# Local attention layers: one pair of PSUM banks for scores, six banks for the rest, new orders on every engine

## The edit

The scores get one pair of banks, 6 and 7, for all four head pairs of a sequence, and all other products share banks 0 to 5. The orders of the parts on TensorE, ScalarE, VectorE and GpSimd are new, with new lists of users. ScalarE's pipeline becomes one step shorter in its numbering (5 for 6), GpSimd's too (2 for 3). The shifted tokens of the second sequence are loaded ahead of the wait for the global part's end and of the weight loads, and `load_x` skips that sequence.

```diff
-    X_AT, OUT_AT, H3_AT, DOWN_AT = 3, 2, 1, 2
-    QK_AT = ((1, 0, 1, 3), (3, 2, 3, 0))
-    TQ_AT, TK_AT, V_AT = (2, 2, 1, 2), (0, 0, 1, 3), (1, 2, 1, 0)
-    S_AT, PT_AT, W_AT = (4, 6, 4, 6), ((0, 3, 2, 2), (2, 0, 3, 1)), (3, 0, 3, 2)
-    GATE_AT, VALUE_AT = (1, 0, 3), (1, 2, 0)
+    X_AT, OUT_AT, H3_AT, DOWN_AT = 0, 2, 1, 5
+    QK_AT = ((2, 3, 3, 0), (0, 4, 4, 4))
+    TQ_AT, TK_AT, V_AT = (5, 4, 2, 1), (2, 3, 3, 5), (3, 1, 0, 1)
+    S_AT, PT_AT, W_AT = (6, 6, 6, 6), ((5, 3, 5, 4), (4, 3, 2, 5)), (1, 0, 2, 4)
+    GATE_AT, VALUE_AT = (2, 1, 2), (0, 1, 0)
...
         def load_x(n):
-            if is_first(n):
+            if isinstance(n, int) and n <= 1:
                 return
             wait_apart(sp, x_written, n + 1, passed_sp)
...
+        wait_apart(sp, xT_ready, 1, passed_sp)
+        shift_tokens(sp, x_slot, seq_tiles(work, 1), x_loaded)
         wait_apart(sp, y_taken, STEPS, passed_sp)
...
```

TensorE's order before, from the first scores of a step to the last:

```diff
...
-            scores(at(s, 1), 0, ((at(s, 2), exp_done, 4, 3),))
-            scores(at(s, 1), 1, ((at(s, 2), exp_done, 4, 4),))
-            project_out(at(s, 2), layer_at(s, 2, l), 0, ((at(s, 0), rope_done[1], 4, 2), (at(s, 1), cq_taken, 4, 4), (at(s, 4), gated_done, 3, 2),))
-            project_qk(at(s, 0), 3, 1, ((at(s, 0), rope_done[0], 4, 2),))
-            project_qk(at(s, 0), 3, 0, ((at(s, 0), rope_done[1], 4, 3),))
-            scores(at(s, 1), 2, ((at(s, 1), exp_done, 4, 1),))
-            turn_normed(at(s, 3), ((at(s, 0), rope_done[0], 4, 3), (at(s, 1), ck_taken, 4, 3), (at(s, 4), gated_done, 3, 1),))
-            turn_half(at(s, 1), 0, 0, ((at(s, 0), rope_done[1], 4, 4), (at(s, 4), gated_done, 3, 3),))
-            turn_half(at(s, 1), 0, 1, ((at(s, 2), mid_done, 1, 1), (at(s, 0), rope_done[1], 4, 2),))
-            scores(at(s, 1), 3, ((at(s, 1), exp_done, 4, 2),))
...
```

TensorE's whole step after (lines without a sign stood in the step before too):

```diff
+            turn_half(at(s, 2), 0, 0, ((at(s, 5), x_written, 1, NB + 1), (at(s, 2), ck_taken, 4, 4),))
+            up_gate(at(s, 4), 0, ((at(s, 3), mid_done, 1, 1), (at(s, 5), gelu_done, 3, 3),))
+            up_gate(at(s, 4), 1, ((at(s, 2), cq_taken, 4, 4), (at(s, 4), h3_split, 1, 1),))
+            turn_half(at(s, 2), 1, 1, ((at(s, 1), rope_done[0], 4, 3), (at(s, 2), ck_taken, 4, 3),))
+            up_value(at(s, 4), 0, ((at(s, 1), rope_done[0], 4, 4), (at(s, 2), v_taken, 4, 3), (at(s, 3), z_taken, 4, 2), (at(s, 5), gated_done, 3, 3),))
+            scores(at(s, 2), 3, ((at(s, 2), exp_done, 4, 3),))
+            up_gate(at(s, 4), 2, ((at(s, 4), gelu_done, 3, 1),))
+            turn_half(at(s, 2), 1, 0, ((at(s, 2), ptB_taken, 4, 2),))
+            up_value(at(s, 4), 1, ((at(s, 4), gelu_done, 3, 2),))
+            turn_half(at(s, 2), 2, 1, ((at(s, 4), gelu_done, 3, 3), (at(s, 3), mid_done, 1, 1), (at(s, 1), rope_done[0], 4, 1),))
+            up_value(at(s, 4), 2, ((at(s, 4), gated_done, 3, 1),))
+            turn_half(at(s, 2), 2, 0, ((at(s, 2), ptA_taken, 4, 1),))
+            project_v(at(s, 1), 0, ((at(s, 2), ptA_taken, 4, 2), (at(s, 1), rope_done[0], 4, 3),))
+            weigh_v(at(s, 2), 0, ((at(s, 4), gated_done, 3, 2), (at(s, 2), cq_taken, 4, 4),))
+            weigh_v(at(s, 2), 1, ((at(s, 4), gated_done, 3, 3), (at(s, 1), rope_done[0], 4, 4),))
             weigh_v(at(s, 2), 2, ((at(s, 2), ptB_taken, 4, 3),))
+            project_v(at(s, 1), 1, ((at(s, 2), z_taken, 4, 1),))
+            turn_half(at(s, 2), 3, 0, ((at(s, 1), rope_done[1], 4, 4), (at(s, 2), ptB_taken, 4, 1),))
+            turn_half(at(s, 2), 3, 1, ((at(s, 2), ptA_taken, 4, 3),))
+            project_v(at(s, 1), 2, ((at(s, 2), z_taken, 4, 2), (at(s, 1), rope_done[0], 4, 4),))
             weigh_v(at(s, 2), 3, ((at(s, 2), ptA_taken, 4, 4),))
+            turn_k(at(s, 1), 0, ((at(s, 2), z_taken, 4, 3), (at(s, 1), rope_done[0], 4, 1),))
+            turn_q(at(s, 1), 0, ((at(s, 2), ptB_taken, 4, 4),))
+            turn_k(at(s, 1), 1, ((at(s, 1), v_taken, 4, 1),))
+            project_v(at(s, 1), 3, ((at(s, 1), v_taken, 4, 2),))
+            turn_x(at(s, 0), ((at(s, 1), v_taken, 4, 3),))
+            turn_q(at(s, 1), 1, ((at(s, 2), z_taken, 4, 4), (at(s, 1), rope_done[1], 4, 4),))
+            turn_q(at(s, 1), 2, ((at(s, 1), ck_taken, 4, 1),))
+            turn_normed(at(s, 3), ((at(s, 1), v_taken, 4, 4), (at(s, 2), z_taken, 4, 1), (at(s, 4), gated_done, 3, 2),))
+            turn_k(at(s, 1), 2, ((at(s, 1), ck_taken, 4, 2),))
+            project_qk(at(s, 0), 0, 1, ((at(s, 0), hT_low, 1, 1),))
+            project_qk(at(s, 0), 1, 1, ((at(s, 1), cq_taken, 4, 2),))
+            project_qk(at(s, 0), 0, 0, ((at(s, 1), cq_taken, 4, 3),))
+            turn_k(at(s, 1), 3, ((at(s, 1), cq_taken, 4, 1),))
+            turn_q(at(s, 1), 3, ((at(s, 3), h3_split, 1, 1), (at(s, 1), v_taken, 4, 4),))
+            project_qk(at(s, 0), 1, 0, ((at(s, 1), ck_taken, 4, 3),))
+            scores(at(s, 1), 0, ((at(s, 2), exp_done, 4, 4),))
+            down(at(s, 4), layer_at(s, 4, l), 0, ((at(s, 1), ck_taken, 4, 4), (at(s, 2), ptB_taken, 4, 4), (at(s, 5), x_written, 1, NB + 1),))
+            down(at(s, 4), layer_at(s, 4, l), 1, ())
+            project_out(at(s, 2), layer_at(s, 2, l), 0, ((at(s, 0), rope_done[0], 4, 1), (at(s, 1), cq_taken, 4, 3), (at(s, 2), z_taken, 4, 3),))
             project_out(at(s, 2), layer_at(s, 2, l), 1, ())
+            project_qk(at(s, 0), 2, 1, ((at(s, 0), rope_done[1], 4, 2),))
+            project_qk(at(s, 0), 2, 0, ((at(s, 0), rope_done[0], 4, 2),))
+            scores(at(s, 1), 1, ((at(s, 1), exp_done, 4, 1),))
+            project_qk(at(s, 0), 3, 0, ((at(s, 0), rope_done[1], 4, 1),))
             project_out(at(s, 2), layer_at(s, 2, l), 2, ())
             project_out(at(s, 2), layer_at(s, 2, l), 3, ())
             down(at(s, 4), layer_at(s, 4, l), 2, ())
             down(at(s, 4), layer_at(s, 4, l), 3, ())
+            turn_half(at(s, 1), 0, 1, ((at(s, 0), rope_done[1], 4, 3), (at(s, 1), cq_taken, 4, 2),))
+            scores(at(s, 1), 2, ((at(s, 1), exp_done, 4, 2),))
+            project_qk(at(s, 0), 3, 1, ((at(s, 1), ptB_taken, 4, 1), (at(s, 0), rope_done[1], 4, 3),))
...
```

ScalarE's step after:

```diff
             take_ptB(at(s, 2), 3)
             take_v(at(s, 1), 0)
             take_v(at(s, 1), 1)
             take_v(at(s, 1), 2)
+            take_z(at(s, 2), 3)
+            take_v(at(s, 1), 3)
             take_x(at(s, 0))
+            take_cq(at(s, 1), 0)
+            take_cq(at(s, 1), 1)
+            take_high(at(s, 3))
+            take_cq(at(s, 1), 2)
+            square(at(s, 0), 0, 1)
+            square(at(s, 0), 1, 1)
+            take_cq(at(s, 1), 3)
             square(at(s, 0), 0, 0)
             square(at(s, 0), 1, 0)
+            norm_out(at(s, 5), layer_at(s, 5, l))
+            exponent(at(s, 1), 0)
+            square(at(s, 0), 2, 1)
+            square(at(s, 0), 2, 0)
+            exponent(at(s, 1), 1)
+            square(at(s, 0), 3, 0)
+            take_ptB(at(s, 1), 0)
+            square(at(s, 0), 3, 1)
+            exponent(at(s, 1), 2)
+            gate(at(s, 3), layer_at(s, 3, l), 0)
+            take_ptB(at(s, 1), 1)
+            gate(at(s, 3), layer_at(s, 3, l), 1)
+            gate(at(s, 3), layer_at(s, 3, l), 2)
+            exponent(at(s, 1), 3)
+            take_ptB(at(s, 1), 2)
+            take_z(at(s, 1), 0)
+            take_z(at(s, 1), 1)
+            norm_mid(at(s, 2))
+            take_z(at(s, 1), 2)
-        run_local(act, step, 6)
+        run_local(act, step, 5)
...
```

VectorE's step after, and GpSimd's depth:

```diff
+            out_moments_of(at(s, 5), layer_at(s, 5, l))
+            row_max(at(s, 2), 2)
+            sum_squares(at(s, 1), 3)
+            rotate(at(s, 1), layer_at(s, 1, l), 3, 0)
+            reciprocal(at(s, 2), 2)
+            mid_moments(at(s, 3))
+            multiply_gate(at(s, 4), layer_at(s, 4, l), 0)
+            row_max(at(s, 2), 3)
+            take_ptA(at(s, 2), 0)
+            take_ptA(at(s, 2), 1)
+            multiply_gate(at(s, 4), layer_at(s, 4, l), 1)
             rotate(at(s, 1), layer_at(s, 1, l), 3, 1)
+            multiply_gate(at(s, 4), layer_at(s, 4, l), 2)
             reciprocal(at(s, 2), 3)
             take_ptA(at(s, 2), 2)
             take_ptA(at(s, 2), 3)
+            take_ck(at(s, 1), 0)
+            take_ck(at(s, 1), 1)
             split_x(at(s, 0))
+            take_ck(at(s, 1), 2)
+            take_low(at(s, 3))
+            rotate(at(s, 0), layer_at(s, 0, l), 0, 1)
+            take_ck(at(s, 1), 3)
+            rotate(at(s, 0), layer_at(s, 0, l), 1, 1)
+            rotate(at(s, 0), layer_at(s, 0, l), 0, 0)
+            row_max(at(s, 1), 0)
+            rotate(at(s, 0), layer_at(s, 0, l), 1, 0)
+            sum_squares(at(s, 0), 0)
+            sum_squares(at(s, 0), 1)
+            rotate(at(s, 0), layer_at(s, 0, l), 2, 1)
+            reciprocal(at(s, 1), 0)
+            row_max(at(s, 1), 1)
+            rotate(at(s, 0), layer_at(s, 0, l), 2, 0)
+            sum_squares(at(s, 0), 2)
+            add_mid(at(s, 2))
+            add_down(at(s, 4))
+            reciprocal(at(s, 1), 1)
...
-        run_local(pool, step, 3, LSTEPS + 4, 3)
```

(73 more changed lines are left out.)

## What the kernel has to compute

```python
def _layer(x, wqkv, qs, ksc, wo, lg, lb, w1, b1, w2, b2):
    h = shift_token(x)                        # half of the columns from the token before
    q, k, v = jnp.split(h @ wqkv, 3, axis=-1) # 8 heads of 64
    q, k = rotary_xpos(l2norm(q) * qs, l2norm(k) * ksc)
    o = local_attention(q, k, v)              # softmax over windows of 64 and the window before
    x = x + o @ wo
    h = layernorm(shift_token(x)) * lg + lb
    a, g = jnp.split(h @ w1 + b1, 2, axis=-1)
    return x + (a * jax.nn.gelu(g, approximate=False)) @ w2 + b2
...
x = _layernorm(x + _L0_attn_ref(x, ...))
for l in range(2):
    y = _layer(y, ...)                        # y starts as x
x = _layernorm(x + y)
```

## Baseline

| what | before |
|---|---|
| measured time, median of 3 (us) | 3254.63 (3250.75 to 3256.49) |
| profiled execution: its own time (us) | 3256.86 |
| profiled execution: span (us) | 3255.0 |
| TensorE busy | 3106.8 us, 95% |
| VectorE busy | 2340.1 us, 72% |
| ScalarE busy | 2283.3 us, 70% |
| GpSimd busy | 1785.7 us, 55% |
| mean granted TensorE clock | 0.988 |

### Its profile

How to read it: one execution, slowest core, us unless ns; L and a number is a source line. 1 busy time by engine, 2 the same in 40 slices (tenths; PEclk the granted TensorE clock), 3 DMA queues, 4 the chain that set the end, 5 groups by cost and what they waited for, 6 DMA issues and landing times.

```text
span 3255.0 us, 76103 instructions
## 1 busy us (share of the span) xinstructions
PE 3106.8 (95%) x25752; PEld 2160.3 (66%) x25752; DVE 2340.1 (72%) x4232; ACT 2283.3 (70%) x6196; POOL 1785.7 (55%) x2282
## 2 busy tenths in 40 slices
PE   7999999999999999999999968999999999999996
PEld 4666666666656656656666646777777777777775
DVE  5777767777767767767777756777777877777773
ACT  5666666666666666666666636777777778888884
POOL 2444344344444434434434457777777777777773
PEclk9999999999999999999999989999999999999998
DMA  5000000000000000000000011111111111222211
GB/s 119 6 11 4 8 12 10 2 12 11 1 12 11 5 9 11 11 3 11 8 1 8 11 46 37 37 36 35 35 35 36 37 44 47 49 49 48 48 47 40
DMA packets 95339, 81.54 MB, mean 25 GB/s; under 512 B 47539, under 2 KB 84413, under 8 KB 92989
## 3 DMA queue, kind: packets, MB, share of 16 engines
q1 hardware_dynamic: 95036, 77.80, 9.7%
HBM read 19.08 MB, written 8.39 MB: 8 GB/s over the span
## 4 chain that ended last, share of the span: by engine, by line
PE 75%; DVE 13%; DMA 4%; issue 4%; ACT 1%; SPq 1%; POOL 1%; DVEq 0%; ACTq 0%; POOLq 0%
PE bank L322 15%; PE bank L340 15%; PE bank L313 13%; PE bank L999 10%; PE bank L262 8%; DMA late<-x_mid 4%; PE bank L350 4%; PE bank L1091 2%; DVE rot_sin L1405 2%; DVE rot L1401 2%; PE bank L1035 2%; PE bank L1043 2%; DVE sumsq L1415 2%; DVE negmax L1432 1%; PE bank L1065 1%
## 5 line engine op out<-in xcount | busy, mean ns | idle before, releaser
L658 POOL TENSOR_SCALAR probs<-probs,rec 128x512 f32<-128x512 f32 x1024 | 696.3, 693 | 973.7 <-DVE rec L449 953.9
L598 ACT ACTIVATE probs<-bank,negmax 128x512 f32<-128x512 f32 x1024 | 692.3, 684 | 321.2 <-DVE negmax L444 300.7
L444 DVE TENSOR_REDUCE negmax<-bank 128x2 f32<-128x1024 f32 x512 | 623.0, 1217 | 370.4 <-PE bank L313 370.4
L322 PEld LDWEIGHTS bank<-ident,probs 128*128 128x128 f32 x4096 | 452.8, 141 | 227.0 <-issue 169.0
L322 PE MATMUL bank<-ident,probs 128*128 128x128 f32 x4096 | 573.9, 278 | 12.5 <-issue 9.9
L340 PE MATMUL bank<-probsT,v 128*64 128x512 f32 x2048 | 498.1, 607 | 0.9 <-DVE late L474 0.9
L313 PE MATMUL bank<-kT,qT 64*128 64x512 f32 x3072 | 465.1, 420 | 1.6 <-DVE kT L439 1.4
L592 ACT ACTIVATE probsT<-bank 128x512 f32<-128x512 f32 x512 | 305.8, 597 | 225.9 <-PE bank L322 225.9
L313 PEld LDWEIGHTS bank<-kT,qT 64*128 64x128 f32 x3072 | 268.3, 186 | 229.1 <-issue 124.8
L1560 POOL TENSOR_TENSOR rot<-rot,rot_sin 128x1024 f32<-128x1024 f32 x128 | 303.9, 2374 | 167.5 <-DVE rot_sin L1405 164.1
L453 DVE COPY probsT<-bank 128x512 f32<-128x512 f32 x512 | 351.2, 686 | 39.2 <-PE bank L322 24.7
(11 more groups left out here) (120 smaller groups left out, 5221.4 us busy)
## 6 DMA issues: line engine op xcount, KB each, us to landing
v_mix<-v SPq DMA_DIRECT2D x32, 512.0 KB, 4.6
v_mix<-v SPq DMA_DIRECT2D x32, 384.0 KB, 6.0
x_slot<-in_L_attn_x SPq DMA_DIRECT2D x16, 256.0 KB, 2.9
work<-in_L_attn_x SPq DMA_DIRECT2D x8, 512.0 KB, 7.3
work<-late SPq DMA_DIRECT2D x16, 256.0 KB, 2.4
resid<-late SPq DMA_DIRECT2D x16, 256.0 KB, 2.1
x_slot<-work SPq DMA_DIRECT2D x32, 128.0 KB
late<-x_mid SPq DMA_DIRECT2D x32, 128.0 KB
```

Of the source, the lines that this page charges most:

```text
L322: last = nc.tensor.transpose(bank[:, 4 + h, k * P:(k + 1) * P], probs[:, t, h, k * P:(k + 1) * P], ident[:, :])
L444: nc.vector.tensor_reduce(negmax[:, t, :], bank[:, 2 * (t % 2):2 * (t % 2) + 2, :], AX_X, ALU.max, negate=True).then_inc(max_ready, 1)
L598: last = nc.scalar.activation(probs[:, t, h, :], bank[:, 2 * (t % 2) + h, :], ACT.Exp, bias=negmax[:, t, h:h + 1], accum_out=sums[:, t, h: ...
L658: nc.gpsimd.tensor_scalar(probs[:, t, h, :], probs[:, t, h, :], rec[:, t, h:h + 1], 1.0, ALU.mult, ALU.mult).then_inc(normed, 1)
```

## A guess before measuring

The prediction took TensorE to bound the local layers: from 3254.6 us it took 21 us (0.7 us a step over some 30 steps) and 5 us at the start, giving 3229 us, range 3195 to 3265.

## On the chip

The edit cost 3.5% of the run time.

The changed kernel takes 3368.22 us (3364.44 to 3372.68) against 3255.56 us in the same rounds, a ratio of 1.0353 (95% interval 1.0341 to 1.0365). The time is lost in the steady steps. VectorE adds the residual (`x_mid`) once in each of the 32 local steps, and the first of these additions to the last give the mean step: (3209.5 - 1981.3) / 31 = 39.62 us before, (3324.5 - 1974.6) / 31 = 43.55 us after. Of 31 x 3.93 = 122 us the start gives 7 us back and the drain 1 us, which leaves the 114.1 us between the two spans.

The account below looks back on a forecast made before the run.

Parts of the forecast that it names:

- TensorE as the bound of a step, and its 1.1 us of idle time as all that can change: Local layers: TensorE idle about 21.7 of 800 us, 1.1 us of a 39.87 us step; only this and stretched products recoverable.
- Six banks that let TensorE run ahead of the copies: Everything but scores gets six banks instead of four, so most of TensorE's 1.1 us waits a step can go.
- The turn of the single score pair, with at least 4.0 us to be filled by other products and 0.4 us a step lost: Next pair's scores wait for row maximum (1.2 us) and exponentials (2.8 us); 4 to 5 us of other products just fit.
- 5 us at the start, from loading the second sequence's tokens earlier: Start of local layers: the 11.07 us token DMA goes ahead of weight loads, so TensorE's wait leaves the path, saving 5 us.
- The other side that was named: Single score pair stalls TensorE each step: 1 us more over 30 steps, less 5 us, gives 3280 us; slower 0.20.

## Review

### Why the prediction was wrong

**The measured cause.** A step of the changed kernel is as long as a loop that closes once a step through the shifted residual: the residual's addition on VectorE, the DMA that shifts it by one token, the layernorm moments, the norms and the scaling of q and k on GpSimd, the transposes of k on TensorE, then VectorE's queue (the copy of k, rotations and sums of the next sequence) up to the next residual. One turn took 43.64 us in the trace, and the mean step grew from 39.62 to 43.55 us. With the moments taken from the unshifted residual, so that this wait drops out, the kernel took 3289 us in place of 3368, 79 of the 113 us that were lost. With the residual only made earlier in the step it took 3330 us. With the exponentials shortened, so that ScalarE is done with the score banks sooner, it took 3361 us. No run gave the scores two pairs of banks again under the new orders, or one pair under the old ones; what the banks alone cost is argued from these runs and not measured.

**TensorE as the bound of a step, and its 1.1 us of idle time as all that can change.** This is the step that failed. TensorE was busy for 1024.12 of 1050 us before, but a path through the shifted residual of nearly the same length ran beside it, and the prediction had no term for what the new orders do to it. The page before told of it: the chain that ended last has 4% of the span in the DMA of the shifted residual; it passes there in 17 of the 32 local steps, some 7.36 us a time. (The step that the prediction measured is not one of them.) After the change it passes there in all 32, and TensorE is busy for 945.85 of 1050 us. The question for a new order is not only whether each gap is filled but how long the longest way round is.

**Six banks that let TensorE run ahead of the copies.** It could not: its largest wait, 40.1 us in 1050 us, is for a gelu that stands behind a gate product, which on VectorE stands behind the moments that wait for the DMA. The Trainium skill (PSUM — Partial Sum Buffer, Engine vs sequencer instructions) says that the queues of ScalarE, VectorE and GpSimd are strict FIFO. The trace agrees: the gate product began at 2781.63 us, right behind the moments, after 2.48 us of idle time.

**The turn of the single score pair, with at least 4.0 us to be filled by other products and 0.4 us a step lost.** As a price in waits this held: TensorE waited 3.9 us in 1250 us, about 0.1 us a step, for the exponentials to leave a score bank. It was the wrong price. The scores of a sequence follow one another after 6.0 to 6.6 us, and they are part of a second loop, because three pairs and the norms lie between one sequence's scores and the next one's. From the trace of the run whose moments were taken from the unshifted residual, the first scores begin 6.2 us ahead of the second (2710.32 and 2716.53), the third pair is normalised at 2731.07, norms, last pair and scaling end at 2749.70, and the next scores follow about 1.7 us later: 41.1 us, as long as that run's step. In this reading that loop is why 34 of the 113 us did not come back; no run shortened it with the wait for the shift gone. Shortening the exponentials did not bring the scores closer together (6.2, 5.9 and 6.6 us), so its length is TensorE's order as much as the banks. Whether it could be brought under 39.6 us with one pair of banks was not tried.

**5 us at the start, from loading the second sequence's tokens earlier.** That transfer did leave the chain; the transposes began at 1912.89 us in place of 1919.18. Of these 6.3 us, 3.9 us are the global part, which ended earlier in that execution (1880.43 and 1884.36), so 2.4 us remain: right in kind, half as large.

**The other side that was named**, a row maximum late behind a rotation and 3280 us, had the sign but neither the mechanism nor the size.

**My first account after the result was wrong too.** The step's growth of 3.9 us was nearly the 4.27 us (the last pair's normalisation and one rotation's addition) that had moved behind the norms on GpSimd, and taking just these out gave 3358 us, 10 us and not 113. An agreement of two sums is no proof when other ways of nearly the same length run beside the one that was summed: in that run the chain passed the shift's DMA in 13 of the 32 steps only, and came to the norms through the third pair's exponentials in others.

### What to carry to other kernels

In a software pipeline of several in-order engines, look for what one step passes to the next, follow it round once through every queue, DMA and semaphore, and add up: that sum is a floor for the step beside the busiest engine's work, and a new order can raise it without adding any work. Shorten such a loop ahead of its longest wait: in this kernel the residual about 5 us earlier gave 39 us. Of the moves behind the wait (a rotation's addition, the last pair's normalisation, ScalarE's normalised rows) three together gave 20 us, and a fourth, the moments behind a gate product and a row maximum, took 5 of them back. The Trainium skill (DMA: Bandwidth & Descriptors, Rules for kernel authors) has the first of these as issuing a DMA early and waiting on its semaphore late; the run with the earlier residual bears that out, as VectorE's 65.8 us of waiting for this DMA went to none.

### What the hardware showed that was not expected

The shift moves 256 KB within the chip's own memory in three DMAs of 128, 127 and 0.8 KB, and the moments wait for all three: 7.34 us from the issue of the last one, a sixth of a step. It is not the 0.8 KB that take so long. The traffic of the changed kernel from 2765 us on, one figure for each half microsecond, has the first DMA at 2772.5 us (238 GB/s) and then about 25 GB/s up to 2779.5 us:

```profile
GB/s 18 18 36 121 336 66 33 0 0 0 0 0 0 0 0 238 31 18 10 13 25 23 25 25 25 25 23 25 21 0 0 0 0 0 0 16 0 0 0 0
```

The packets say which: the 128 of 1 KB of the first DMA (128 partitions) all started within 0.5 us, and the 127 of the second (127 partitions, as it shifts by one) started one after another, 42 ns apart for the most part, from 2773.31 to 2779.40 us. So it is this one DMA that the moments wait for. Another shape of it was not tried.

And 4.27 us of GpSimd work put behind that wait in the kernel before cost 10.8 us a step, 340 us in all against 3251.55 us in the same rounds, with the mean granted clock of TensorE at 0.945 against 0.988.
